# Cross-attention and a quantised feed-forward on one core: products with the values taken with the chances as the standing operand

**Profile.** The page is one execution under the profiler, slowest core; times in us unless marked ns, Lnnn a source line. Parts: engine busy times, 40 slices in busy tenths (PEclk is TensorE's granted clock), DMA queues, the critical chain, the costliest instruction groups (busy, mean ns, idle before and its releaser), DMA issues.

```text
span 1556.7 us, 23732 instructions
## 1 busy us (share of the span) xinstructions
PE 1495.4 (96%) x8007; PEld 749.9 (48%) x8007; DVE 1097.8 (71%) x2017; ACT 637.8 (41%) x1166; POOL 649.9 (42%) x843
## 2 busy tenths in 40 slices
PE   5999989999899999999999999979899999999999
PEld 3544445554444655444465544434444444444444
DVE  6345764666586456768566767763898999999995
ACT  4356555555456554555555555650111111111110
POOL 3178785555479545558655555671000000000000
PEclk9999999999999999999999999999999999999999
DMA  9299998878999875999979999998943333234223
GB/s 270 59 256 220 275 250 194 196 179 230 292 276 233 209 177 136 242 305 250 248 150 221 252 273 283 229 202 231 315 121 90 87 86 99 77 86 111 79 71 95
DMA packets 487663, 297.87 MB, mean 191 GB/s; under 512 B 405853, under 2 KB 444305, under 8 KB 486417
## 3 DMA queue, kind: packets, MB, share of 16 engines
q1 hardware_dynamic: 487569, 296.68, 77.2%
HBM read 143.13 MB, written 46.69 MB: 122 GB/s over the span
## 4 chain that ended last, share of the span: by engine, by line
PE 75%; SPq 8%; DMA 7%; POOL 4%; DVE 4%; issue 2%; ACT 1%; DVEq 0%; ACTq 0%
PE ps_s L1622 18%; PE ps_g L949 10%; PE ps_g L950 10%; PE ps_g L951 10%; PE ps_g L1669 9%; PE ps_s L1046 7%; SPq L820 4%; DMA pT<-p_nat 3%; PE ps_o L1062 3%; PE ps_o L1063 3%; PE ps_o L1065 3%; POOL p_nat L927 1%; POOL p_f L922 1%; SPq L800 1%; PE ps_s L1047 1%
## 5 line engine op out<-in xcount | busy, mean ns | idle before, releaser
L927 POOL TENSOR_TENSOR p_nat<-p_f,p_nat 128x512 f16<-128x512 f32 x256 | 302.1, 1180 | 101.3 <-ACT p_nat L1163 101.2
L922 POOL TENSOR_SCALAR p_f<-p_f,small 128x576 f32<-128x576 f32 x256 | 208.8, 816 | 296.8 <-DVE small L1285 296.0
L1280 DVE TENSOR_REDUCE small<-ps_s 128x1 f32<-128x576 f32 x256 | 192.1, 751 | 192.5 <-PE ps_s L1047 191.8
L1152 ACT ACTIVATE p_f<-ps_s,small 128x576 f32<-128x576 f32 x256 | 188.0, 734 | 168.1 <-DVE small L1280 163.5
L1046 PE MATMUL ps_s<-k,q 96*128 96x512 f16 x768 | 223.9, 381 | 8.7 <-ACT p_f L1152 5.3
L1622 PE MATMUL ps_s<-w_gu_sb,xT 128*128 128x512 bf16 (+1 forms) x1152 | 226.5, 357 | 5.6 <-DVE g_sb L1761 4.1
L1163 ACT ACTIVATE p_nat<-p_f 128x576 f16<-128x576 f32 x256 | 173.3, 677 | 141.8 <-POOL p_f L922 82.3
L1694 ACT ACTIVATE g_sb<-g_sb,sx 128x512 f32<-128x512 f32 (+1 forms) x128 | 74.5, 582 | 376.6 <-DVE g_sb L1761 329.1
L1607 POOL TENSOR_TENSOR rstd<-var_eps,minus_half 128x1 f32<-128x1 f32 x16 | 8.8, 548 | 425.6 <-DVE var_eps L1716 425.6
L1622 PEld LDWEIGHTS ps_s<-w_gu_sb,xT 128*128 128x128 bf16 x1152 | 112.3, 98 | 117.3 <-DVE g_sb L1761 8.6
L949 PE MATMUL ps_g<-wo,o 128*128 128x512 f16 x384 | 146.1, 380 | 4.1 <-DVE x_acc L1348 2.6
(11 more groups left out here) (124 smaller groups left out, 2487.2 us busy)
## 6 DMA issues: line engine op xcount, KB each, us to landing
w_in<-w_gu SPq DMA_DIRECT2D x40, 512.0 KB, 4.8
wq<-wq_c SPq DMA_DIRECT2D x36, 512.0 KB, 5.1
wo<-wo_c SPq DMA_DIRECT2D x24, 768.0 KB, 5.6
gu_q<-w_t SPq DMA_DIRECT2D x44, 256.0 KB, 4.6
w_in<-w_dn SPq DMA_DIRECT2D x8, 1376.0 KB, 7.1
x_ln<-x SPq DMA_DIRECT2D x17, 512.0 KB, 3.6
x_acc<-x SPq DMA_DIRECT2D x4, 2048.0 KB, 8.7
x<-x_acc SPq DMA_DIRECT2D x8, 1024.0 KB, 8.5
```

The lines of the kernel that those rows point to most:

```text
L922: nc.gpsimd.tensor_scalar(f, f, inv_sum[:, j % 2, t:t + 1], P_UP, ALU.mult, ALU.mult).then_inc(p_scaled, 1)
L927: nc.gpsimd.tensor_tensor(h[:, S + C:2 * S], f[:, 0:T], h[:, 0:T], ALU.subtract)
L1152: nc.scalar.activation(p_f[:, tile(b, j, t) % NF, :], scores(t), ACT.Exp, bias=neg_max[:, j % 2, t:t + 1], accum_out=sums[:, j % 2, t:t + ...
L1280: nc.vector.tensor_reduce(neg_max[:, j % 2, t:t + 1], scores(t), AX.X, ALU.max, negate=True).then_inc(mx_done, 1)
```

**Starting point.**

- measured time, median of 3 (lowest, highest): 1553.87 us (1553.52, 1557.43)
- profiled execution, span: 1556.7 us
- PE (matmuls) busy: 1495.4 us, 96% of the span
- PEld (weight loads) busy: 749.9 us, 48%
- DVE / ACT / POOL busy: 1097.8 / 637.8 / 649.9 us
- attention, then feed-forward, on TensorE: up to about 1077 us, from there to the end
- products with the values (ps_o): idle of PE before them that ended with the transposing DMA of the chances: 16.8 us, in 6 waits, longest 6.2 us
- scaling of the chances on POOL (128x576): 256 instructions of 816 ns

**Task.**

```python
def attention(latents, context, Wq, Wk, Wv, Wo):          # B=4, q_len=512, H=16, KV=4, HD=96
    hidden = jnp.concatenate([context, latents], axis=1)  # 576 rows
    q = (latents @ Wq.T); k = (hidden @ Wk.T); v = (hidden @ Wv.T)   # split in heads
    scores = jnp.einsum('bkgqd,bksd->bkgqs', q, k) * scale
    attn = jax.nn.softmax(scores.astype(jnp.float32), axis=-1)
    out = jnp.einsum('bkgqs,bksd->bkgqd', attn, v)
    return out @ Wo.T

def ffn(x, w_gate, w_up, w_down):                         # hidden 2752
    gate = qlinear(x, w_gate); up = qlinear(x, w_up)      # both operands rounded to 8 bits
    return qlinear(silu(gate) * up, w_down)

x = x + attention(layernorm(x), ctx, Wq, Wk, Wv, Wo)
x = x + ffn(layernorm(x), w_gate, w_up, w_down)
```

**Change tried.** The chances become the standing operand (128 keys by 128 queries) and the values the moving one (96 columns): 14 matmuls for each tile of 128 queries, 56 a head, each tile waiting only for its own transpose. The result has the queries on the partitions and four tiles of 96 columns in one bank. The row sums are no longer applied to the chances: log(512) is added to the negated maximum, so the exponential comes out scaled by 512, and its sum with it; one reciprocal of four sums a head, and ScalarE and VectorE multiply by it as they take the output from PSUM (four instructions each where one was). GpSimd's scaling falls away. The output is written to o_nat, heads of a group side by side, and turned by two transposing DMAs a group (128 x 1536 each, 32 in all) in place of the 48 small moves; rows of the output weights are laid out to fit. The table of side work moves some output projections a little later. In the feed-forward the last block of the down product is multiplied over all 128 rows in place of 64.

```diff
...
 P_UP = 2.0 ** 9
+LOG_P_UP = math.log(P_UP)
 AREA = 186368
...
 
-HIGH, LOW = 5.0, 5.9
-NF = 4
+HIGH, LOW = 2.5, 3.4
+NF = 3
+NI = 3
 NN = 4
...
 SIDE = (
-    "L20 L21 |", "Q10 |", "Q11 |", "Q12 |", "Q20 |", "Q21 |", "Q22 O00 |", "O01 | O02 O03 O04",
+    "L20 L21 |", "Q10 |", "Q11 |", "Q12 |", "Q20 |", "Q21 |", "Q22 | O00", "O01 | O02 O03 O04",
     "Q30a | Q30b O05 Q31", "O06 | O07 Q32", "O10 | O11 O12", "O13 | O14 O15", "O16 O17 | Q00", "Q01 K00 | K01",
...
     "-O35 | -O36 -O37", "Q21a | Q21b Q22", "O00 | O01 O02 O03", "Q30a | Q30b O04", "O05 | O06 O07 Q31", "Q32 O10 |",
-    "O11 O12 O13 |", "O14 O15 |", "O16 O17 |", "O20 |", "O21 |",
-    "| -T -O22 -O23 -O24 -O25", "-O26 G0 G1 G2 | -O27 G3 -O30 -O31 -O32 -O33 -O34 -O35 -O36 -O37",
+    "O11 O12 O13 |", "O14 O15 |", "O16 | O17", "| O20", "O21 |",
+    "| -T -O22 -O23 -O24", "G0 G1 G2 | -O25 -O26 -O27 G3 -O30 -O31 -O32 -O33 -O34 -O35 -O36 -O37",
 )
...
     ahead, rest = [side_items(s // H, part) for part in SIDE[s].split("|")]
-    values = [("PV", *divmod(s - 2, H), t) for t in range(ST)] if 2 <= s < B * H + 2 else []
+    values = [("PV", *divmod(s - 2, H), t) for t in range(TT)] if 2 <= s < B * H + 2 else []
     return ahead, values, rest
...
             dve.append((t + -0.62, "max", b, j, k))
-            dve.append((t + 2.0, "invert", b, j, k))
+            if k == TT - 1:
+                dve.append((t + 3.0, "invert", b, j))
             act += [(t + 1.4, "exp", b, j, k), (t + HIGH, "high", b, j, k)]
-            pool += [(t + 2.4, "scaled", b, j, k), (t + LOW, "low", b, j, k)]
-            free = END["PV", *divmod(b * H + j - 2, H), TT] + 0.3 if b * H + j >= 2 else 0.0
+            pool.append((t + LOW, "low", b, j, k))
+            free = END["PV", *divmod(b * H + j - 2, H), k] + 0.3 if b * H + j >= 2 else 0.0
             sp.append((max(t + TURN, free), "turn_p", b, j, k))
-        elif o[0] == "PV" and o[3] == TT:
+        elif o[0] == "PV" and o[3] == TT - 1:
             b, j = o[1:3]
             act.append((t + -0.7, "out_hi", b, j))
             dve.append((t + 0.58, "out_lo", b, j))
-            if HEADS[j % G] == G - 1:
-                sp.append((t + 0.78, "move_o", b, j // G))
+            if j % G == G - 1:
+                sp += [(t + 1.8 + 0.1 * i, "turn_o", b, j // G, i) for i in range(2)]
         elif o[0] == "X" and o[3] == parts(o[2]) - 1:
...
 ACT_ORDER, DVE_ORDER, POOL_ORDER, SP_ORDER = engine_events()
+HEAD_STEPS = [(what, a[0] * H + a[1]) for _, what, *a in DVE_ORDER if what in ("invert", "out_lo")]
+assert all(HEAD_STEPS.index(("out_lo", h)) < HEAD_STEPS.index(("invert", h + NI)) for h in range(B * H - NI))
 
...
         ("pT", [P, 2, PB, T], F16),
+        ("o_nat", [P, TT, 2, G * HD], F16),
         ("x_acc", [P, TT, D], F32),
         ("wo2", [P, 2, 2, HALF], F16),
-        ("o2", [P, 2, 2, QC, T], F16),
-        ("o3", [P, 2, T], F16),
+        ("o2", [P, 2, TT, 2 * QC, P], F16),
         ("stats", [P, 2, 6], F32),
-        ("small", [P, 48], F32),
+        ("small", [P, 52], F32),
     )
...
     w_first, w_first_in, x2_out = kept.w_first, kept.w_first_in, kept.x2_out
-    (xc, xh, xnT, wq2, w_in, w_int, w_t, v_hi, v_lo, q2, k2, p_f, p_nat, pT, x_acc, wo2, o2, o3, stats, small) = tensors
+    (xc, xh, xnT, wq2, w_in, w_int, w_t, v_hi, v_lo, q2, k2, p_f, p_nat, pT, o_nat, x_acc, wo2, o2, stats, small) = tensors
 
...
     var_eps, rstd = small[:, 8:12], small[:, 12:16]
-    sums, inv_sum, neg_max = [small[:, a:a + 8].rearrange("p (j t) -> p j t", j=2) for a in (16, 24, 32)]
-    w_amax, w_inv = small[:, 40:42], small[:, 42:43]
+    sums, inv_sum = [small[:, a:a + NI * TT].rearrange("p (j t) -> p j t", j=NI) for a in (16, 28)]
+    neg_max = small[:, 40:48].rearrange("p (j t) -> p j t", j=2)
+    w_amax, w_inv = small[:, 48:50], small[:, 50:51]
 
...
 
-    def out_rows(j):
-
-        kv, g = group_of(j)
-        if g == G - 1:
-            return o3[0:HD, 0, :], o3[0:HD, 1, :]
-        return o2[0:HD, kv % 2, 0, g, :], o2[0:HD, kv % 2, 1, g, :]
+    def out_part(j, t, half):
+
+        g = group_of(j)[1]
+        return o_nat[:, t, half, g * HD:(g + 1) * HD]
+
+    def out_sum(t):
+        return ps_o[:, t * HD:(t + 1) * HD]
+
+    def inverse(b, j, t):
+        return inv_sum[:, head(b, j) % NI, t:t + 1]
 
...
         def turn_p(b, j, t):
-            if t == 0 and head(b, j) >= 2:
-                sp.wait_ge(pv_done, head(b, j) - 1)
+            if head(b, j) >= 2:
+                sp.wait_ge(pv_done, tile(b, j, t) - 2 * TT + 1)
             sp.wait_ge(p_low, tile(b, j, t) + 1)
...
 
-        def move_o(b, kv):
-
-            sp.wait_ge(o_lo_s, head(b, kv * G + HEADS.index(G - 1)) + 1)
-            for c in range(QC):
-                sp.dma_start(o2[HD:P, kv % 2, :, c, :], o3[32 * c:32 * c + 32, :, :]).then_inc(o_moved, EV)
+        def turn_o(b, kv, i):
+
+            sp.wait_ge(o_lo_s, head(b, (kv + 1) * G))
+            n = b * KV + kv - 2
+            if n >= 0 and i == 0:
+                filled(sp, (n // KV, ("WO", n % KV, TT - 1, 1)))
+            sp.nop(nofuse=True)
+            rows = slice(2 * i, 2 * i + 2)
+            sp.dma_start_transpose(o2[:, kv % 2, rows, :, :].rearrange("p t c q -> p (t c) q"),
+                                   o_nat[:, rows, :, :].rearrange("p t h d -> p (t h d)")).then_inc(o_turned[i], EV)
 
...
 
-        def chances_scaled(b, j, t):
-
-            f = p_f[:, tile(b, j, t) % NF, :]
-            pool.wait_ge(inv_done, tile(b, j, t) + 1)
-            nc.gpsimd.tensor_scalar(f, f, inv_sum[:, j % 2, t:t + 1], P_UP, ALU.mult, ALU.mult).then_inc(p_scaled, 1)
-
         def chances_lo(b, j, t):
             f, h = p_f[:, tile(b, j, t) % NF, :], p_nat[:, t % NN, :]
             pool.wait_ge(p_high, tile(b, j, t) + 1)
             nc.gpsimd.tensor_tensor(h[:, S + C:2 * S], f[:, 0:T], h[:, 0:T], ALU.subtract)
             nc.gpsimd.tensor_tensor(h[:, S:S + C], f[:, T:S], h[:, T:S], ALU.subtract).then_inc(p_low, 1)
 
-        run = {"power": power, "tokens_lo": tokens_lo, "context_lo": context_lo, "scaled": chances_scaled, "low": chances_lo,
+        run = {"power": power, "tokens_lo": tokens_lo, "context_lo": context_lo, "low": chances_lo,
                **ffn["gpsimd"](pool)}
...
             if t == 0 and h == 0:
-                pe.wait_ge(o_lo_s, head(b, (kv + 1) * G))
-                pe.wait_ge(o_moved, (b * KV + kv + 1) * QC * EV)
+                pe.wait_ge(o_turned[0], (b * KV + kv + 1) * EV)
+            if t == 2 and h == 0:
+                pe.wait_ge(o_turned[1], (b * KV + kv + 1) * EV)
             if t == 0:
                 if b:
                     pe.wait_ge(wo_in[h], ((b - 1) * KV + kv + 1) * EV)
                 else:
                     freed(pe, ITEM["o", kv, h])
             claim(use)
-            ts = slice(t * P, (t + 1) * P)
+            o = o2[:, kv % 2, t, :, :]
             ws = [slice(c * 512, (c + 1) * 512) for c in range(QC)]
-            three(bank(use)[:], [(o2[:, kv % 2, 0, c, ts], o2[:, kv % 2, 1, c, ts], wo2[:, h, 0, w], wo2[:, h, 1, w])
+            three(bank(use)[:], [(o[:, c, :], o[:, QC + c, :], wo2[:, h, 0, w], wo2[:, h, 1, w])
                                  for c, w in enumerate(ws)], True, True)
...
         def pv_tile(b, j, t):
+
             kv = j // G
             if t == 0:
                 if j == 0:
                     evacuated(pe, values_use(b))
                 if head(b, j):
                     pe.wait_ge(o_lo_s, head(b, j))
-                for i in range(TT):
-                    pe.wait_ge(p_turned[i], (head(b, j) + 1) * EV)
-            o = ps_o[0:HD, :]
-            p = pT[:, j % 2, :, :]
-            row = t if t < TT else TT + b % 2
-            nc.tensor.matmul(o, v_lo[:, row, kv, :], p[:, t, :], start=(t == 0), stop=False)
-            mm = nc.tensor.matmul(o, v_hi[:, row, kv, :], p[:, t, :], start=False, stop=(t == TT))
-            if t < TT:
-                nc.tensor.matmul(o, v_hi[:, t, kv, :], p[:, ST + t, :], start=False, stop=False)
-            else:
-                mm.then_inc(pv_done, 1)
+            pe.wait_ge(p_turned[t], (head(b, j) + 1) * EV)
+            p = pT[:, j % 2, :, t * P:(t + 1) * P]
+            for m in range(ST):
+                row = m if m < TT else TT + b % 2
+                nc.tensor.matmul(out_sum(t), p[:, m, :], v_lo[:, row, kv, :], start=(m == 0), stop=False)
+                nc.tensor.matmul(out_sum(t), p[:, m, :], v_hi[:, row, kv, :], start=False, stop=False)
+            for m in range(TT):
+                mm = nc.tensor.matmul(out_sum(t), p[:, ST + m, :], v_hi[:, m, kv, :], start=False, stop=(m == TT - 1))
+            mm.then_inc(pv_done, 1)
 
...
             nc.scalar.activation(p_f[:, tile(b, j, t) % NF, :], scores(t), ACT.Exp, bias=neg_max[:, j % 2, t:t + 1],
-                                 accum_out=sums[:, j % 2, t:t + 1]).then_inc(p_done, 1)
+                                 accum_out=sums[:, head(b, j) % NI, t:t + 1]).then_inc(p_done, 1)
 
```

(71 more changed lines are left out.)

**Forecast.** The prediction took TensorE to bound the attention, with DMA close behind at a share of 0.96. From 1553.9 us it took off 41 for shorter products and added 11 for new waits: about 1524 us, range 1508 to 1550.

**Effect.** Change in run time: +0.68%.

The changed kernel took 1566.17 us (median of 6, 1562.84 to 1571.02) against 1557.33 us (1553.52 to 1560.05) of the kernel before: ratio 1.0068, 95% interval 1.005 to 1.0085. It is slower by 0.7%, where 2% faster was predicted.

A forecast was written before the change was run, and what follows sets the result against it.

The forecast's parts named there:

- What bounds the kernel: In the attention TensorE is the bound, busy 889.9 of 920 us; the DMA share of 0.96 leaves little room.
- The products with the values: Attention: 56 matmuls of 96 columns replace 14 of 512 a head, 2.38 us for 3.02, saving 41 us on TensorE.
- What was called off the path: GpSimd's 209 us of scaling, spared reciprocals, four-part evictions, VectorE additions: off the path; the down block costs nothing that matters.
- What is given back: Attention DMA: 32 output transposes, 196 us of flight, against 48 moves, 144 us; 10 to 12 us of new TensorE waits.
- The other side: Attention: DMA becomes the limit, hides the gain, and 52 us of added flight outweighs it; near 1565 us, slower 0.12.

**Why the prediction was wrong.**

**The outcome.** 1524 us were predicted, and the changed kernel took 1566.17 us against 1557.33 us. The main cause: the transposing DMAs hold up the work, and what TensorE gained it lost again in waits behind them and in the slower clock after such waits. With plain copies of the same bytes (the data is then not turned) in place of the transposes of chances and attention output, in both kernels, the change is worth 34.2 us.

**What bounds the kernel.** The prediction took TensorE as the bound of the attention, with the DMA engines, at a share of 0.96, close behind. Both fit the traces: from 150 to 1000 us TensorE was busy for 835 of 850 us before, at a DMA share of 0.96. But it then treated the second as a small correction to the first.

**The products with the values: right.** Expected were 42.5 ns for each matmul of 96 columns and 41 us saved; the trace has 14 in 0.59 us, 42 ns each, 2.36 us a head in place of 3.02, so 42 us less work for TensorE. Loads of 128x128 weights did not show between them. The Trainium skill, "TensorE: Matmul & The Clock Gate", section "Back-to-back issue gap", has a formula for an isolated matmul at the warm clock, columns over 2.4 plus 2.5 ns; worked out for 96 columns, that is an estimate of 42.5 ns, and the trace agrees. The same section says that a stream of weight loads and matmuls costs more than this formula, about 81 ns at 128 columns; that does not fit the 42 ns at 96 columns here, and the measurement decides.

**What was called off the path: right in the main.** GpSimd's 209 us of scaling are gone and the kernel was no faster for it; no run put them back alone. The last down block, multiplied over all rows, cost nothing: the stretch behind the attention took 479 us before and 478 after. The evictions in four parts were taken as free, and with one instruction each the changed kernel took 1561 us in place of 1566: a small cost at most, at the edge of what the runs resolve.

**What is given back: the step that failed.** The prediction set 10 to 12 us of new waits of TensorE on transposes against the gain. The trace has 52 us given back: TensorE's idle time rose by 39 us (61.3 to 100.1), and its busy time fell by only 29 us where 42 us of work were saved, so 13 more were lost. 42 less 52 gives, but for rounding, the 9.6 us by which the profiled execution got longer. The term was missized in three ways.

- The price was read from the wrong quantity. Flights (issue to landing) were added up: 6.1 us each, 196 us, for 32 transposes of the output against 144 us for the 48 moves that they replace. In the trace the 32 transposes land after 4.1 us each, 131 us, so by flights the change would have relieved the DMA. Yet the DMA work grew: the packet records summed over 16 engines and divided by 16 give 1206 us before and 1284 after. There are 49,152 more packets of 256 bytes (32 transposes of 1536), and the time of all packets of that size rose by 95 us, from 582 to 677. 36 transposes put into the kernel before, which add 41,472 such packets and whose result nobody reads, cost 24 us.
- Only the added transposes were charged. The 256 old ones were taken as carried, because TensorE had waited for them only 16.8 us. But with 42 us less work for TensorE in some 1077 they are wanted sooner. With the added ones replaced by plain copies in long rows the changed kernel still took 1552.7 us, 13 us less and no more, and TensorE waited 33 us on exponentials. With the 256 old ones made plain copies too it took 1498.4 us.
- The clock was given no term. After a wait of 5.0 us the granted clock stood at 0.50 (1.2 GHz), and a 512-column matmul held the engine 0.40 us in place of 0.22. In all 62 us were at 1.2 GHz against 24 before, and TensorE was busy for 54 and 20 us of them. Half of the 34 us between them, 17 us, is an estimate of what the slower clock added to the busy time, near the 13 us that are missing there. The Trainium skill, "TensorE: Matmul & The Clock Gate", section "HAM oscillation — how this bites in real kernels", describes this pattern, waits on DMA after which the matmuls start cold; the trace agrees, with 1.2 GHz after the wait of 5.0 us.

**The main cause.** The DMA side had no room, and the transposes fill it. The change makes TensorE's work shorter by 42 us, and the DMA work longer, in a stretch where the DMA share is already 0.96. With the transposes of the chances and of the output all made plain copies of the same bytes the change is worth 34.2 us (1532.59 to 1498.38, 2.2%); with the transposes in place it costs 0.7%. So transposes swallow some 45 us. The way: a late transpose keeps its source tile in use, ScalarE's rounding waits for that tile (59 us in all before, 88 after), the exponentials stand behind it, and TensorE waits for a score bank; the wait of TensorE on exponentials went from 5.3 to 35.2 us. That the load on the engines counts by itself is shown by a run that leaves three quarters of each gate and up load out, with the same transposes and the same issues: the changed kernel took 1550 us, some 15 less.

**What it is not.** Not the new places of the chances' rounding, low part and transposes in the queues: with the old ones the changed kernel took 1571 us. And for the 32 added transposes not chiefly the time in which SyncE issues: as copies in 256-byte pieces, issued in 0.71 us each, the kernel took 9 us more than with copies in long rows, issued in 0.58 us, while from the pieces to the transposes, issued in 1.83 us, there are only 3 to 4 us, within the noise. The Trainium skill, "DMA: Bandwidth & Descriptors", section "Why small descriptors are slow (HBM only)", says that transfers from SBUF to SBUF do not suffer from small descriptors; here they did, by these 9 us of the kernel's time, and the measurement decides.

**The other side.** The prediction named this very way to a slower kernel, the DMA as the limit, with 1565 us, and gave it 0.12. Its mechanism was right, its number came from the flights and is near the measured one by luck, and its chance was too low for a stretch whose DMA share was 0.96.

**What stays open.** Making the 256 transposes of the chances plain copies takes away both packets of 256 bytes and time of SyncE: an issue took 1.55 us in the changed kernel (median; 1.38 before) and takes 0.47 us as a plain copy. SyncE was issuing for 648 of the 850 us from 150 to 1000 us, 346 with plain copies, and its queue is 19% of the chain that ended last, against 8% before. So a SyncE that is late with its issues stands as a rival beside the load of the engines, and how the 45 us are parted between the two was not separated for these 256; for the 32 added ones the packets are most of it. What the clock costs by itself was not tried either: the 17 us above are an estimate.

**What to carry to other kernels.**

Before shortening the work of a bound engine, look at the share of the second resource in that same stretch: at 0.96 there was no room left here, and a change that adds to it while it shortens the first can end slower, as 42 us saved against 52 us given back. Price a DMA by the time of its packets and of its issue, not by its flight, and transposes, in 256-byte packets, above all. And test such a gain by leaving the second resource's work out of both kernels: the difference of those twins tells what the change is worth once that limit is lifted (34 us here), and so what to mend next.

**What the runs showed of the hardware.**

- A sequence of 96-column matmuls, each with a new 128x128 float16 weight load, runs at 42 ns a matmul at the full clock.
- The DMA share in the windows view does not follow the bytes, and it can pass 1.0: 1.01 at 234 GB/s with transposes, 0.75 at 251 GB/s with plain copies of the same data. The packets of the chances' transposes took 24.5 ns for 256 bytes in the kernel before, those of the plain copies 99 ns for 2304 bytes: 2.2 times as long for each byte with transposes.
- A transpose of 1152 columns that nobody needs, in a loaded stretch, cost 0.66 us of the kernel's time; each landed after 4.1 us (median) and took SyncE 1.37 us to issue, so neither of these is its price.
- Copies of 384 KB from SBUF to SBUF in 256-byte pieces landed after 5.0 us, in rows of 3 KB after 3.9 us.
